# A graph layer with attention and an MLP: new orders, turned denominators, a matrix divided when it is copied, and a share copied into PSUM first

### Which function is being tuned?

```python
xn = _layernorm(x)                       # 512 nodes, 1024 features
# gnn: 8192 edges in three kinds
e_f = relu([xn[src], xn[dst]] @ W_kind + b_kind)
logit = e_f @ W_a + b_a
ex = exp(logit - segment_max(logit, dst)[dst])
alpha = ex / segment_sum(ex, dst)[dst]
z = segment_sum(alpha * xn[src], dst)
gnn = relu([xn, z] @ W + b)              # W_hn: first 128 nodes, W_on: the others
# mix: linear attention, 16 heads
q, k = elu(q) + 1, elu(k) + 1
o = (q @ (k.T @ v)) * (1 / (q @ k.sum() + 1e-8))
mix = o @ w_proj + b_proj
x = x + gnn + mix
# ffn: layernorm, 8-bit rounded linear, gelu, layernorm, 8-bit rounded linear
return x + ffn(_layernorm(x))
```

### What was edited?

Each part, in the order of the diff: the edge tiles are dealt out anew. The denominators of the attention are computed with nodes on partitions, inverted there, and transposed back (`turn_den`). For table chunks the load of the next second weight half is issued between the stores. From chunk HHT0 on, `seed(c, -1)` stands ahead of `hi_half(c + 1, 1)`. The edge-attention matrix is summed and divided by its sums while it is copied out of PSUM, instead of the lower products being scaled afterwards. The upper share is copied into the banks (`seed_top`), and the lower products accumulate onto it. VectorE's order at the end is new.

```diff
-TILES = {HHT0: (1, 1), T5: (1, 3), HHB0: (3, 1), T6: (1, 3), HHT1: (3, 1), T7: (0, 3), HHB1: (3, 1), K0: (0, 3),
-         V0: (2, 2), K1: (3, 4), V1: (2, 3), Q0: (3, 4), Q1: (2, 3), HN0: (1, 1), ON0: (0, 1), PR0: (2, 3),
-         PR1: (2, 2)}
+TILES = {HHT0: (2, 0), T5: (1, 3), HHB0: (3, 2), T6: (1, 1), HHT1: (4, 0), T7: (2, 4), HHB1: (2, 2), K0: (1, 1), V0: (1, 2), K1: (4, 3), V1: (0, 6), Q0: (3, 4), Q1: (0, 3), HN0: (1, 1), ON0: (1, 0), PR0: (1, 3), PR1: (2, 4)}
-ATTEND = {(HN0, 1, 0): [(0, 0), (0, 1)], ...
-DEN8 = {(Q1, 1, 0): 0, (ON0, 0, 1): 1}
-KV_AT = {(K1, 0, 0): 0, (Q0, 0, 0): 1}
+ATTEND = {(HN0, 0, 0): [(0, 0), (0, 1)], ...
+DEN8 = {(Q1, 0, 3): 0, (ON0, 0, 1): 1}
+TURN_AT = {(HN0, 0, 0): 0, (ON0, 0, 2): 1}
+KV_AT = {(K1, 0, 0): 0, (Q0, 0, 1): 1}
@@ sync, table chunks
                 for m in range(MT):
+                    if m == 2:
+                        load_next(c + 2, 1)
                     store(m % 2, table_tiles[...], was_read(c, m))
...
-            if c < ON1:
+            if c < ON1 and c not in TABLES:
                 load_next(c + 2, 1)
@@ scalar, chunk loop
+            if HHT0 <= c < ON1:
+                seed(c, -1)
             if c < ON1:
                 hi_half(c + 1, 1)
...
-            seed(c, -1)
+            if c < HHT0 or c == ON1:
+                seed(c, -1)
@@ scalar, end
         act.wait_ge(A_psum, 1)
+        act.wait_ge(den_ready, 1)
         for b in range(0, NB, 2):
-            act.activation(A_raw[:, b, :], bank[4 + b][:, :], ACT.Copy, accum_out=den[:, b:b + 1]).then_inc(A_copied, 1)
+            act.activation(A_raw[:, b, :], bank[4 + b][:, :], ACT.Copy, scale=rden[:, b:b + 1]).then_inc(A_copied, 1)
+        def seed_top(q):
+            m, col = ORDER[q // 2], q % 2 * CW
+            if q == 0:
+                act.wait_ge(top_loaded, 16 * MT)
+                act.wait_ge(banks_open, 1)
+            if q >= 4:
+                act.wait_ge(bot_evac, q - 3)
+            act.activation(bank[q % 4][:, :], top[:, m, col:col + CW], ACT.Copy).then_inc(top_seeded, 1)
         for k in range(KT):
...
+            if k >= 4:
+                seed_top(k - 4)
...
         scale_rows(0)
+        seed_top(4)
         copy_qT(0)
+        seed_top(5)
         gelu(0)
         scale_rows(1)
         copy_qT(1)
+        seed_top(6)
         gelu(1)
+        seed_top(7)
@@ vector
         def invert_den(a):
             dve.wait_ge(den8_psum, a + 1)
             if a:
+                dve.wait_ge(rz_psum, 1)
+            step(dve.tensor_scalar(z_nodes[:, :], bank[7][:, 0:8 * MT], 1e-8, None, ALU.add))
+            dve.reciprocal(z_nodes[:, :], z_nodes[:, :]).then_inc(rz_nodes, 1)
+        def split_den(a):
+            dve.wait_ge(rz_psum, a + 1)
+            if a:
                 dve.wait_ge(att_psum, 4)
-            step(dve.tensor_scalar(rz, bank[7][0:8, :], 1e-8, None, ALU.add))
-            step(dve.reciprocal(rz, rz))
+            step(dve.tensor_copy(rz, bank[7][0:8, :]))
             step(dve.tensor_copy(rz_hl[64:72, :], rz))
...
         dve.wait_ge(A_psum, 1)
+        for b in range(NB):
+            ins = dve.tensor_reduce(den[:, b:b + 1], bank[4 + b][:, :], AX.X, ALU.add)
+        step(ins)
+        step(dve.tensor_scalar(rden[:, :], den[:, :], 1e-30, None, ALU.max))
+        dve.reciprocal(rden[:, :], rden[:, :]).then_inc(den_ready, 1)
+        dve.wait_ge(den_ready, 1)
         for b in range(1, NB, 2):
-            dve.tensor_copy(A_raw[:, b, :], bank[4 + b][:, :]).then_inc(A_copied_here, 1)
+            dve.tensor_scalar(A_raw[:, b, :], bank[4 + b][:, :], rden[:, b:b + 1], None, ALU.mult).then_inc(A_copied_here, 1)
@@ finish_rows
-                dve.scalar_tensor_tensor(out=top[:, m, cols], in0=bank[q % 4][:, :], scalar=rden[:, m:m + 1], in1=top[:, m, cols],
-                                         op0=ALU.mult, op1=ALU.add).then_inc(bot_evac, 1)
                 dve.wait_ge(x_summed[m], 16)
+                dve.scalar_tensor_tensor(out=x2[:, m, cols], in0=bank[q % 4][:, :], scalar=0.0, in1=x2[:, m, cols],
+                                         op0=ALU.max, op1=ALU.add).then_inc(bot_evac, 1)
                 dve.wait_ge(bot_evac, q + 1)
-                step(dve.scalar_tensor_tensor(out=x2[:, m, cols], in0=top[:, m, cols], scalar=0.0, in1=x2[:, m, cols],
-                                              op0=ALU.max, op1=ALU.add))
                 ins = dve.bn_stats(stats[:, m, c, :], x2[:, m, cols])
@@ order of the end on VectorE
-        finish_rows(2)
         hidden(0)
         norm_hidden(0)
         round_in(1)
+        finish_rows(2)
         norm_in(2)
+        hidden(1)
+        quantise_in(2)
         quantise_hidden(0)
-        quantise_in(2)
-        hidden(1)
         norm_hidden(1)
         round_in(2)
+        mlp_out(0)
+        quantise_hidden(1)
         finish_rows(3)
-        quantise_hidden(1)
         norm_in(3)
-        mlp_out(0)
+        hidden(2)
         quantise_in(3)
-        hidden(2)
         norm_hidden(2)
         round_in(3)
         quantise_hidden(2)
-        mlp_out(1)
         hidden(3)
         norm_hidden(3)
+        mlp_out(1)
+        quantise_hidden(3)
         mlp_out(2)
-        quantise_hidden(3)
         mlp_out(3)
@@ tensor
-            for j in range(4):
-                pair = 4 * a + j
-                last = pe.matmul(bank[7][0:8, :], ks8[:, 8 * pair:8 * pair + 8], qT[a][:, j, :], start=j == 0, stop=j == 3)
+            for m in range(MT):
+                for j in range(4):
+                    pair = 4 * a + j
+                    last = pe.matmul(bank[7][:, 8 * m:8 * m + 8], qT[a][:, j, m * P:(m + 1) * P], ks8[:, 8 * pair:8 * pair + 8],
+                                     start=j == 0, stop=j == 3)
+        def turn_den(a):
+            pe.wait_ge(rz_nodes, a + 1)
+            for m in range(MT):
+                last = pe.transpose(bank[7][0:8, m * P:(m + 1) * P], z_nodes[:, 8 * m:8 * m + 8], ident[:, :])
+            last.then_inc(rz_psum, 1)
...
+            if k == 1:
+                for b in range(MT):
+                    ins = pe.matmul(bank[b][:, :], zeros[:, :], iota[:, :], start=True, stop=True)
+                ins.then_inc(banks_open, 1)
@@ bottom
-            if q >= 4:
-                pe.wait_ge(bot_evac, q - 3)
+            pe.wait_ge(top_seeded, q + 1)
```

More of the change, by code:

```diff
@@ L94 @@
        [("z", a, j) for a in range(2) for j in range(4)]
-ATTEND = {(HN0, 1, 0): [(0, 0), (0, 1)], (ON0, 0, 0): [(0, 2), (0, 3)], (ON0, 1, 0): [(1, 0), (1, 1)], (ON0, 1, 2): [(1, 2), (1, 3)]}
-DEN8 = {(Q1, 1, 0): 0, (ON0, 0, 1): 1}
-KV_AT = {(K1, 0, 0): 0, (Q0, 0, 0): 1}
+ATTEND = {(HN0, 0, 0): [(0, 0), (0, 1)], (ON0, 0, 0): [(0, 2), (0, 3)], (ON0, 1, 0): [(1, 0), (1, 1)], (ON0, 1, 2): [(1, 2), (1, 3)]}
+DEN8 = {(Q1, 0, 3): 0, (ON0, 0, 1): 1}
+TURN_AT = {(HN0, 0, 0): 0, (ON0, 0, 2): 1}
+KV_AT = {(K1, 0, 0): 0, (Q0, 0, 1): 1}
 MAX_AT = (PR1, 1, 2)
@@ L262, in build @@
     den = sb("den", [P, NB], F32)
+    z_nodes = sb("z_nodes", [P, 8 * MT], F32)
     rden = sb("rden", [P, NB], F32)
@@ L345, in build @@
     rz_done = sem("rz_done")
+    rz_nodes = sem("rz_nodes")
+    rz_psum = sem("rz_psum")
     att_psum = sem("att_psum")
@@ L372, in build @@
     A_copied_here = sem("A_copied_here")
+    den_ready = sem("den_ready")
+    banks_open = sem("banks_open")
+    top_seeded = sem("top_seeded")
     AT_psum = sem("AT_psum")
@@ L947, in _ @@
         copy_qT(3)
+        gelu(3)
         copy_q2T(2)
-        gelu(3)
         copy_q2T(3)
@@ L1399, in _ @@
                     add_kq("q", 1, j)
+                    if j == 1:
+                        split_den(0)
             if c == PR0:
@@ L1418, in _ @@
             edge_work(c, 1)
+            if c == ON0:
+                split_den(1)
             if c == K1:
@@ L1454, in _ @@
             dve.tensor_tensor(AT_lo[:, s, :], bank[s][:, :], f32(AT_hi[:, s, :]), ALU.subtract).then_inc(A_lo_done, 1)
[L1455 to L1461, removed]
         for k in range(KT):
@@ L1469, in _ @@
                 lo_half(BON1, int(k == 7))
-        dve.wait_ge(top_loaded, 16 * MT)
         def finish_rows(j):
@@ L1674, in chunk_product @@
                         den8(DEN8[c, h, i])
+                    if (c, h, i) in TURN_AT:
+                        turn_den(TURN_AT[c, h, i])
                     for a, j in ATTEND.get((c, h, i), ()):
@@ L1951, in bottom @@
                     w = (raw, bhn1)[c][:, k // 4, (k % 4) * CW:(k % 4 + 1) * CW]
-                    last = pe.matmul(bank[q % 4][:, :], z0[:, k, :], w, start=k == 0, stop=k == KT - 1)
+                    last = pe.matmul(bank[q % 4][:, :], z0[:, k, :], w, start=False, stop=k == KT - 1, skip_group_check=True)
                 last.then_inc(prod_ready, 1)
@@ L1957, in bottom @@
                 pe.wait_ge(w_lo_done, 2 * chunk + h + 1)
-                last = half_product(q % 4, chunk, h, ORDER[j], xT, h == 0, h == 1,
+                last = half_product(q % 4, chunk, h, ORDER[j], xT, False, h == 1,
```

### What does the profiler show before the change?

The page is one execution under the profiler, slowest core; times in us unless marked ns, Lnnn a source line. Parts: engine busy times, 40 slices in busy tenths (PEclk is TensorE's granted clock), DMA queues, the critical chain, the costliest instruction groups (busy, mean ns, idle before and its releaser), DMA issues.

```text
span 687.4 us, 8270 instructions
## 1 busy us (share of the span) xinstructions
PE 613.1 (89%) x2772; PEld 463.3 (67%) x2774; DVE 519.0 (75%) x852; ACT 278.4 (40%) x440; POOL 214.0 (31%) x179
## 2 busy tenths in 40 slices
PE   3999999899896997999999996989999779998642
PEld 2888888688685886888888763558875217886321
DVE  7778934469794875979799797869767997567666
ACT  3234423343523425474654436534334665401202
POOL 3000124317473360637657552042000000232210
PEclk9999999999999898999999998999999999999785
DMA  8854375989999698679979995467782033986213
GB/s 325 334 185 130 134 273 186 355 314 340 416 383 403 215 373 319 234 280 385 411 250 399 350 319 179 175 226 268 235 290 95 7 118 118 315 267 171 42 35 119
DMA packets 44334, 171.43 MB, mean 249 GB/s; under 512 B 5508, under 2 KB 5892, under 8 KB 37124
## 3 DMA queue, kind: packets, MB, share of 16 engines
q1 hardware_dynamic: 19440, 86.19, 33.7%
q0 software_dynamic: 21744, 79.90, 33.0%
q10 hardware_dynamic: 3108, 4.81, 2.6%
HBM read 154.08 MB, written 16.80 MB: 249 GB/s over the span
## 4 chain that ended last, share of the span: by engine, by line
PE 60%; DVE 14%; DMA 10%; issue 9%; ACT 5%; DVEq 0%; SPq 0%; ACTq 0%
PE bank_low L1619 16%; PE bank_low L1621 16%; PE bank_low L1620 16%; DMA w_raw<-in_wt 5%; DMA edge_tables<-stage 3%; PE bank_low L1952 2%; DVE hot_src L1370 2%; PE bank_high L1619 2%; DVE w_lo L1007 2%; PE bank_high L1621 2%; PE bank_high L1620 2%; DVE gathered_rows L1186 1%; DVE hot_dst L1350 1%; DMA x_in<-in_x 1%; DVE gathered_rows L1192 1%
## 5 line engine op out<-in xcount | busy, mean ns | idle before, releaser
L1619 PE MATMUL bank_low<-w_hi,xT_hi 128*128 128x512 f32 x484 | 195.6, 404 | 19.2 <-ACT bank_low L740 16.7
L1620 PE MATMUL bank_low<-w_lo,xT_hi 128*128 128x512 f32 x484 | 192.0, 397 | 0.0
L1621 PE MATMUL bank_low<-w_hi,xT_lo 128*128 128x512 f32 x484 | 191.8, 396 | 0.0
L622 POOL DMA_INDIRECT gathered_rows<-edge_tables,src_row x68 | 98.3, 1446 | 190.4 <-DVE gathered_rows L1192 158.8
L1007 DVE TENSOR_TENSOR w_lo<-w_raw,w_hi 128x2048 fp32r<-128x2048 f32 x49 | 112.1, 2289 | 56.2 <-ACT w_hi L709 53.5
L709 ACT ACTIVATE w_hi<-w_raw 128x2048 fp32r<-128x2048 f32 x49 | 93.7, 1914 | 135.2 <-PE bank_low L1621 91.0
L1619 PEld LDWEIGHTS bank_low<-w_hi,xT_hi 128*128 128x128 f32 x484 | 93.3, 193 | 41.6 <-issue 16.8
L1621 PEld LDWEIGHTS bank_low<-w_hi,xT_lo 128*128 128x128 f32 x484 | 93.0, 192 | 20.2
L1620 PEld LDWEIGHTS bank_low<-w_lo,xT_hi 128*128 128x128 f32 x484 | 93.5, 193 | 19.1
L1192 DVE SCALAR_TENSOR_TENSOR gathered_rows<-gathered_rows,wa_bc 128x1024 f32<-128x1024 f32 x68 | 83.3, 1225 | 2.3
L1186 DVE TENSOR_TENSOR gathered_rows<-gathered_rows,gathered_dst 128x1024 f32<-128x1024 f32 x68 | 82.9, 1219 | 0.1
(11 more groups left out here) (299 smaller groups left out, 894.5 us busy)
## 6 DMA issues: line engine op xcount, KB each, us to landing
w_raw<-in_wt SPq DMA_DIRECT2D x54, 1024.0 KB
edge_tables<-stage SPq DMA_DIRECT2D x32, 256.0 KB
bias_bc<-in_bias_rows ACTq DMA_DIRECT2D x16, 256.0 KB
x_in<-in_x SPq DMA_DIRECT2D x4, 512.0 KB, 9.1
xn_scratch<-xn SPq DMA_DIRECT2D x4, 512.0 KB, 6.8
node_top<-stage SPq DMA_DIRECT2D x8, 256.0 KB
mix_out<-stage SPq DMA_DIRECT2D x8, 256.0 KB
xn_raw<-xn_scratch SPq DMA_DIRECT2D x4, 512.0 KB, 7.9
```

Of the source, the lines that this page charges most:

```text
L622: pool.indirect_dma_start(dest, None, table_d[0:nodes, :], bass.IndirectOffsetOnAxis(ap=index[:, t:t + 1].bitcast(U32), axis=0), compute_o ...
L1619: pe.matmul(dest, lh, rh, start=start and i == 0, stop=False, skip_group_check=True)
L1620: pe.matmul(dest, lh, rl, start=False, stop=False, skip_group_check=True)
L1621: last = pe.matmul(dest, ll, rh, start=False, stop=last_one, skip_group_check=True)
```

### How long did it take before?

| | |
|---|---|
| median of three runs | 690.84 us |
| profiled execution, its own time | 689.17 us |
| its span | 687.4 us |
| TensorE matmuls busy | 613.1 us (89%) |
| VectorE busy | 519.0 us (75%) |
| ScalarE busy | 278.4 us (40%) |
| 180 to 240 us: TensorE busy, granted clock, DMA share, GB/s | 52.07 us, 0.91, 0.91, 346 |
| 640 to 688 us: TensorE busy, granted clock, DMA share, GB/s | 24.84 us, 0.68, 0.24, 66 |

### What happened to the run time?

The kernel now needs 4.2% less time.

The changed kernel took 661.5 us (median of four runs, 658.63 to 665.17) against 690.5 us before: ratio 0.958, 95% interval 0.951 to 0.965, so 29 us less. The profiled execution took 658.63 us, its span is 656.8 us against 687.4.

What follows compares the result with a forecast made beforehand. With TensorE busy for 613.1 of 687.4 us, the prediction took its standing still as what counts. It summed 12 + 4 + 1 + 3 - 2 = 18 us off 690.84, giving 673 us, range 663 to 685.

Steps and rivals of the forecast that it cites:

- The bias pauses: TensorE's 16.7 us of waits, in four pieces, on ScalarE's bias copies before the products; 12 us counted as gained.
- the fourth pause and the denominators: One of four waits in the 16.7 us on bias copies; the turned denominators' transposes counted only within about 2 us of costs.
- The fear of a full DMA: DMA engines are 91% busy around the bias pauses, and a faster TensorE asks more of them; no separate size.
- VectorE's edge work: Around the bias pauses, VectorE's edge work was called close as well; no separate size.
- The end: Gains at the kernel's end: 4 us from a wait, 1 from a faster product, 3 from the last rows.
- the pause ahead of the second transposing of rows: At the end, TensorE waits 5.1 us while VectorE finishes third-block rows first; moving that work behind gains 4 us.
- a faster product behind it: At the end, two like products took 9.19 and 6.88 us; fewer pauses bring the first nearer the second, 1 us.
- the last rows: After 660.26, no VectorE addition for the upper share, and quantising and an output step leave their way: 3 us.
- The costs: Four bank-opening products, the turned denominators' transposes and small steps: about 2 us against the gains.
- the four bank-opening products: Added products on TensorE, counted within the about 2 us of costs.
- The sums ahead of the matrix copies: Some 3 us of VectorE work, said to lie behind the last upper product; no term in the sum.
- The forecast's way to a slower time: ScalarE blocks on the upper share's late load at each seed, saturated DMA eats the bias gain: about 694 us; chance 0.04.

### Why was the prediction right in its direction and too small?

**What was forecast, and the cause of the outcome.** The forecast was 673 us, 18 us less, in a range of 663 to 685; the kernel took 661.5 us, 29 less. The main cause is that TensorE waits less for work that came late on ScalarE and VectorE: it stands still for 25.8 us less, and is busy for 4.8 us less at a mean granted clock of 0.976 instead of 0.956. There are three places. ScalarE's bias copies no longer stand behind a weight copy in the first half, VectorE's denominators no longer hold up the rows of Q1 in the middle, and VectorE's order at the end is better. With the bias copies alone moved the kernel took 680.7 us, with the new denominators alone 684.2, with the new order of the end alone 682.0.

Against the terms of the sum: 12 us were counted for all four pauses on bias copies, and at PR0, behind the last of them, the lead is 20.9 us (14.4 up to Q0 and 6.5 from there); 8 us for the end, and it is 12.0; 2 us of costs, and 1.5 are lost between PR0 and the lower products. The ratios of the three kernels to the one before, 0.985, 0.989 and 0.987, multiply to 0.962, near the 0.958 of the whole change. That doesn't show that the gains are independent: with the bias copies moved and the edge tiles dealt out anew, but the old denominators, the kernel took 672.2 us (0.974), and the stretch from Q0 to PR0 was already 5.5 us shorter.

**The bias pauses: right, for three of four.** The forecast read that ScalarE, which serves in order, copied the bias rows behind a weight half that was still on its way, and counted 12 of 16.7 us in four pauses. Three of them (2.63, 5.31 and 3.61 us ahead of T6, T7 and K0) were that, and vanish when the bias copies alone are moved. They vanish as well when only the load is issued between the stores and the copies stay (678.3 us): the wait needs both a late load and the order. In the whole change the lead is 14.4 us at the start of Q0. Of this, 2.2 us stand already ahead of T6's pause, where two kernels with no edit up to there lay 2.3 us behind and 0.5 ahead; so these three pauses gave about the 12 us that were counted for four.

**The step that failed first: the fourth pause and the denominators.** The forecast put the 5.11 us ahead of ON0 down to the order of the bias copies too, and booked the new denominators only as a cost in a sum of 2 us. The trace of the kernel before says otherwise. VectorE inverts an 8x512 tile, and ScalarE's last rows of Q1 wait for VectorE's additions behind it (start, us, what, idle before):

```profile
408.31 3.35 DVE L1284 RECIPROCAL rz<-rz 8x512 f32<-8x512 f32 x1
411.69 0.42 DVE L1285 CAST rz_hl<-rz 8x512 fp32r<-8x512 f32 x1
...
413.65 0.69 ACT L765 ACTIVATE tmp<-bank_low,nbq 128x512 f32<-128x512 f32 x1 [8.53 <-DVE qT L1261]
...
416.18 0.69 ACT L766 ACTIVATE qT<-bank_low,bq_sb 128x512 f32<-128x512 f32 x1
...
417.29 3.70 ACT L709 ACTIVATE w_hi<-w_raw 128x2048 fp32r<-128x2048 f32 x2
...
421.18 1.62 ACT L740 ACTIVATE bank_low<-bias_bc 128x512 f32<-128x512 f32 x3
```

The last product of Q1 started at 408.20, but ScalarE copied its last row at 416.18 and the bias at 421.18. Between an edge tile and the row additions, VectorE spends 5.2 us on the denominators, 3.35 of them on the inversion. With the new denominators alone the inversion, now of 128x32 elements, takes 0.35 us, the last row's copy comes 1.2 us behind the last product instead of 8.0, and no wait for the bias is left there, though the bias copies had not been moved. That kernel took 684.2 us. With the bias copies alone moved, on the other hand, the pause ahead of ON0 stayed, 4.7 us long, as a wait on the low weight part. So the copies' order was not its cause; VectorE's lateness was. How much of the remedy is the quicker inversion and how much its new place is open, and it is not the only remedy: with the bias copies moved and two edge tiles fewer in the first half of Q1, but the old denominators, 2.7 us of the pause are left. In the whole change the stretch from Q0 to PR0 is 6.5 us shorter, where the forecast had only a share of its 12 us and a cost.

The Trainium skill, on the page "VectorE: DVE Perf Modes", section "Why `tensor_reduce` can't reduce along partition axis", says that each partition is a lane of its own and that work streams along the free dimension. The trace agrees: 4096 elements on 8 partitions took 3.35 us and 4096 on 128 partitions 0.35.

**A pause cost more than its length.** The forecast priced the pauses by their length at most, and put nothing down for the clock behind them. Here is TensorE around the first of them and the next one in the kernel before (columns: window, its us, busy us and instructions of PE, PEld, DVE, ACT and POOL, granted clock, DMA share, GB/s):

```profile
176.00:180.70 4.70, 4.70 (x21) 3.57 (x19) 2.63 (x4) 0.78 (x1) 3.16 (x4) 1.00 1.01 418
180.70:183.30 2.60, 0.01 (x1) 0.00 (x0) 1.43 (x1) 2.60 (x6) 0.41 (x1) 1.00 1.00 416
183.30:187.00 3.70, 3.66 (x9) 2.95 (x10) 3.49 (x5) 3.23 (x4) 0.00 (x0) 0.54 1.03 412
187.00:191.00 4.00, 4.00 (x19) 3.28 (x19) 3.80 (x4) 1.01 (x4) 2.87 (x2) 1.00 1.03 415
...
223.40:228.00 4.60, 4.54 (x11) 3.65 (x12) 1.60 (x2) 4.13 (x7) 0.00 (x0) 0.53 0.74 253
```

After 2.6 us without a product, TensorE ran 3.7 us at a granted clock of 0.54, so nearly all at the lower of its two levels (1.2 and 2.4 GHz); only 9 matmuls fell into them, where 19 fell into the 4.0 us behind. After 5.3 us it was 4.6 us at 0.53. The chunks behind the two pauses took 23.63 and 24.02 us; with the pauses gone 21.92 and 21.95. That is 3.8 us more for two pauses of 7.9.

The Trainium skill, on the page "TensorE: Matmul & The Clock Gate", section "Wait — 56ns, not 53.3ns?", gives 426.7 ns from start to start of 512-column products at the lower clock and 215.7 ns at the full one. The trace's timeline has them 0.43 and 0.23 us apart: it agrees at the lower clock and is a little longer at the full one.

**The fear of a full DMA: wrong.** The forecast took over a quarter off the bias gain, in part because the DMA engines were 91% busy, at 346 GB/s, between 180 and 240 us. After the change the same window has:

```profile
180.00:240.00 60.00, 60.00 (x265) 49.25 (x264) 51.77 (x65) 27.11 (x40) 35.20 (x28) 1.00 1.02 406
```

TensorE never stands still in it, at full clock, while the DMA moves 406 GB/s. The busy share of before held no such limit.

**VectorE's edge work: named, but without a price of its own.** The forecast called VectorE's edge work close, and it was: with the bias copies alone moved a pause of 8.0 us came up ahead of V0, where VectorE had five edge tiles to do ahead of the K rows. With the new dealing of the tiles added, the kernel went from 680.7 to 672.2 us. In the whole change the dealing is worth nothing that can be measured: with the old one put back the kernel took 660.6 us, though a pause of 6.8 us was back, which it made up behind the kv products.

**The end: right in kind, 12.0 us instead of 8.** The forecast counted 4 us for the pause ahead of the second transposing of rows, 1 for a faster product behind it and 3 for the last rows. From the lower products' start to the second block's `up` product it is 5.6 us shorter, from there to the start of the last block's second product 2.6 us, of which the faster product is 2.3 (9.4 to 7.1 us on TensorE's timeline), and behind that 3.9 us. So each of the three was put too low. With the new order alone the kernel had 10.7 of these 12.0 us. That leaves 1.3 for the copy of the upper share into PSUM and all else, no more than the 1.4 us by which kernels with the old end differ.

**The costs: right, and small.** The z products, which hold the four bank-opening products, take 22.78 us from their start to the lower products instead of 21.85. The sums ahead of the matrix copies cost nothing that is seen beyond 0.4 us: from the first hot product to the matrix's transposes it is 56.71 us against 56.33. The denominators' transposes lie in the stretch that got shorter and have no price of their own. The forecast's way to a slower time, ScalarE held up by the late load of the upper share, did not come: none of the eight copies of that share has idle time before it on ScalarE.

### What carries over to other kernels?

Before a wait is put down to the instruction that stands ahead of it, follow that engine back until it stops waiting: the same line of a wait list had two causes here, a weight copy ahead in ScalarE's order for three pauses and late VectorE work for the fourth. Count what a pause leaves behind on TensorE's clock with it, and expect that a cured pause may bring up the next engine's, so that single gains need not add. A busy share of 0.91 told here how much the DMA did, not how much it could do.

### What was not expected of the hardware?

- Behind a pause of 2.63 us TensorE ran 3.7 us at a granted clock of 0.54; the chunk there took 1.7 us more than without the pause.
- The inversion of 512 elements for each partition took 3.35 us on VectorE, against 0.42 us for a copy between tiles in SBUF of the same 8x512 shape and 0.68 for one out of PSUM; 32 elements for each of 128 partitions took 0.35.
- The DMA moved 406 GB/s over 60 us beside a TensorE that never waited.
